# A vision-transformer layer with routed experts: TensorE's filler products on constants are taken out

**Profile.** The page is one execution under the profiler, slowest core; times in us unless marked ns, Lnnn a source line. Parts: engine busy times, 40 slices in busy tenths (PEclk is TensorE's granted clock), DMA queues, the critical chain, the costliest instruction groups (busy, mean ns, idle before and its releaser), DMA issues.

```text
span 118.0 us, 3422 instructions
## 1 busy us (share of the span) xinstructions
PE 100.7 (85%) x1333; PEld 82.1 (70%) x1333; DVE 65.9 (56%) x200; ACT 38.7 (33%) x89; POOL 26.9 (23%) x51
## 2 busy tenths in 40 slices
PE   6999987989999689899999999999973697699500
PEld 2467865768689678549999979789673677688300
DVE  0010777788989848669557897644352325344510
ACT  0031445959872604470354510603302200220000
POOL 5000394300000673200021111405014001400440
PEclk9999999999999999999999999999999999999996
DMA  3999499999999999999940000599999995100000
GB/s 61 362 324 397 125 352 441 439 428 444 439 416 415 425 296 276 400 422 433 428 178 6 8 0 7 108 373 380 419 324 411 376 429 228 37 6 6 6 32 29
DMA packets 6247, 31.52 MB, mean 267 GB/s; under 512 B 1599, under 2 KB 2898, under 8 KB 4692
## 3 DMA queue, kind: packets, MB, share of 16 engines
q1 hardware_dynamic: 4084, 28.62, 62.5%
q10 hardware_dynamic: 1856, 2.11, 5.0%
q0 software_dynamic: 288, 0.53, 1.2%
HBM read 30.73 MB, written 0.79 MB: 267 GB/s over the span
## 4 chain that ended last, share of the span: by engine, by line
issue 34%; PE 16%; DVE 15%; POOL 14%; DMA 7%; ACT 5%; ACTq 3%; POOLq 3%; DVEq 0%
DMA slots<-uv_wT_d 7%; PE bank L906 6%; POOL rstd L489 5%; PE bank L879 3%; POOL w_room L520 3%; POOL out L531 3%; PE bank L730 3%; ACTq L572 2%; DVE uT L987 2%; ACT w_room L587 2%; ACT uT L593 1%; POOL w_room L496 1%; POOLq L556 1%; DVE z L987 1%; DVE rotary L1061 1%
## 5 line engine op out<-in xcount | busy, mean ns | idle before, releaser
L906 PE MATMUL bank<-xc,slots 128*64 128x64 f32 x768 | 24.2, 222 | 4.1 <-DVE v L1215 3.5
L906 PEld LDWEIGHTS bank<-xc,slots 128*64 128x64 f32 x768 | 23.7, 138 | 5.1 <-issue 4.5
L937 PE MATMUL bank<-slots,v 128*64 128x256 f32 x192 | 21.8, 381 | 0.0
L671 ACT ACTIVATE v<-v 128x256 f32<-128x256 f32 x24 | 9.2, 417 | 30.3 <-DVE v L1215 30.3
L489 POOL TENSOR_TENSOR rstd<-vare,minus_half 128x1 f32<-128x1 f32 x14 | 8.5, 606 | 43.3 <-DVE vare L982 43.2
L937 PEld LDWEIGHTS bank<-slots,v 128*64 128x64 f32 x192 | 14.7, 137 | 4.9
L730 PE MATMUL bank<-w_room 128*128 128x512 f32 x54 | 13.6, 399 | 0.8 <-DVE w_room L1027 0.4
L698 PE MATMUL bank<-slots 128*128 128x256 f32 x48 | 12.3, 410 | 0.2 <-DMA slots<-embed_wT_d 0.2
L730 PEld LDWEIGHTS bank<-w_room 128*128 128x128 f32 x54 | 9.7, 188 | 3.5 <-issue 1.4
L698 PEld LDWEIGHTS bank<-slots 128*128 128x128 f32 x48 | 9.6, 206 | 3.1 <-DMA slots<-embed_wT_d 1.1
L1239 DVE SCALAR_TENSOR_TENSOR rotary<-bank,wt,rotary 128x256 f32<-128x256 f32 x6 | 2.9, 483 | 10.8 <-PE bank L937 10.8
(11 more groups left out here) (129 smaller groups left out, 135.0 us busy)
## 6 DMA issues: line engine op xcount, KB each, us to landing
slots<-expert_w_d SPq DMA_DIRECT2D x12, 2048.0 KB, 16.9
slots<-patchesT_d SPq DMA_DIRECT2D x6, 256.0 KB, 6.4
slots<-embed_wT_d ACTq DMA_DIRECT2D x6, 128.0 KB, 4.6
slots<-uv_wT_d ACTq DMA_DIRECT2D x1, 640.0 KB, 8.3
slots<-uv_wT_d SPq DMA_DIRECT2D x1, 512.0 KB, 4.3
slots<-o_wT_d SPq DMA_DIRECT2D x1, 512.0 KB, 4.8
rotary<-expert_b_d SPq DMA_DIRECT2D x2, 256.0 KB, 13.5
rows<-param_rows_d ACTq DMA_DIRECT2D x1, 384.0 KB, 8.3
```

Of the source, the lines that this page charges most:

```text
L671: act.activation(hid[:, p % 2, blocks, side(n)], hid[:, p % 2, blocks, side(n)], ACT.Relu)\
L906: mm = pe.matmul(hid_bank(n, c // 4)[at:at + P // 2, c % 4 * CHUNK:(c % 4 + 1) * CHUNK], w1(n % SLOTS)[:, k, c * P + at:c * P + at + P // ...
L937: mm = pe.matmul(yc_bank(p)[side(n), :], hid[:, p % 2, c, side(n)], w2((2 * p + n) % SLOTS)[:, c, :], start=(c == 0), stop=(c == DK - 1))
```

**Starting point.**

| what | value |
|---|---|
| median of 3 runs | 121.01 us (120.13 to 121.07) |
| the profiled execution, and its span | 119.74 us, 118.0 us |
| mean granted clock of TensorE | 0.99 |
| TensorE busy | 100.7 us (85% of the span) |
| VectorE busy | 65.9 us (56%) |
| ScalarE busy | 38.7 us (33%) |
| GpSimd busy | 26.9 us (23%) |
| products on ones | 22, 7.0 us busy in the page's sum |

**Computes.**

```python
h = einsum('bnf,of->bno', patches(x), W) + b + pos_emb      # 768 -> 256
xn = layernorm(h) * ln_w + ln_b
u, v, base = split(silu(xn @ uv_w.T + uv_b))                # 512, 512, 128
q, k = rope(base * gamma + beta)
att = square(relu(q @ k.T / sqrt(128) + bias[rel]))
h = layernorm(h + (u * (att @ v)) @ o_w.T + o_b + h)
probs = softmax(h @ gate_w.T)                               # 8 experts
e = argmax(probs)
y = relu(h @ w1[e] + b1[e]) @ w2[e] + b2[e]                 # 256 -> 1024 -> 256
out = layernorm(h + y * probs[e])
```

**Change tried.** The helper and all its calls go: seven products ahead of the embedding with the wait for the matrix of ones, four after tile 0's logits, two after tile 1's, five after the last logits, and four after the ranks. Everything else stays, and so does the matrix of ones, which the ranks use.

```diff
-WARMUP = 7
...
-            def keep_busy(times, free):
-                for _ in range(times):
-                    pe.matmul(free[:, :], ones[:, :], ones[:, :].unsqueeze(1).to_broadcast([P, 4, P]), start=True,
-                              stop=True)
-
-            pe.wait_ge(made_const, 1)
-            keep_busy(WARMUP, bank[5])
-
             for k in range(PHASE_K):
                 pe.wait_ge(in_x[k], 32)
...
             turn_h2(1)
             logits(0)
-            keep_busy(4, bank[5])
             turn_h2(2)
             logits(1)
-            keep_busy(2, bank[5])
             turn_h2(3)
             logits(2)
             logits(3)
-            keep_busy(5, bank[7])
...
             last.then_inc(rank_done, 1)
-            keep_busy(4, bank[0])
```

**Predicted.** The prediction took input arrival, a chain of short dependent steps through all engines, and VectorE's route chain as bounds. A later clock rise adds +0.6 to +1.5 us, likely +1.2, giving 122.3 us, range 121.0 to 124.6.

**After the run.** The edit cost 3.2% of the run time.

The kernel without the 22 products takes 124.06 us (median, 123.06 to 125.9) where the kernel before takes 120.51 us in the same comparison: a ratio of 1.032, 95% interval 1.027 to 1.038. So it is slower, by 3.2% where about 1% was forecast. The profiled execution took 124.61 us, its span is 122.9 us, and the mean granted clock is 0.94 instead of 0.99.

A forecast was written before the change was run, and what follows sets the result against it.

The forecast's parts named there:

- The step that failed: Around the logits: one chance in five that TensorE's clock falls, doubling the sort and part of the experts' start, +2 to +3 us.
- Nothing removed stood in the chain itself: Whole change: no removed product is in the bounding chain; they fill gaps or wait, so nothing is won directly.
- The front: Embedding's start: without the seven products the clock rises at 9 to 10 us, not about 7; likely +1.2 us.
- Slack: After tile 0's sum on VectorE: the only slack seen is TensorE's wait of 0.63 us at 17.97, on the same chain.
- Waits for transfers as a cushion: Embedding's start: transfers still landing hide a little of the loss; if they absorb it, the kernel ends at 121.0 us.
- The sum: Whole kernel: +0.6 to +1.5 us, likely +1.2, from the later clock rise, without the fall around the logits.

**Why the prediction had the direction right and the size wrong.**

**The main cause.** The kernel is slower mainly because the products around the ranks had kept TensorE's clock up through the stage that picks and sorts by expert (the gate's stage). With the fifteen late products alone taken out (the four, two, five and four around the logits and ranks), the kernel took 123.69 us beside 119.59, 2.9% slower (1.9 to 3.9), nearly all of the 3.2% of the whole change. In every trace with the clock at the upper level, the way from the first transpose of the tokens normalised after the attention to the experts' first product takes 14.04 us. Where the clock fell to 0.50 it takes 15.98 to 17.05 us. The sort's first 16 records alone go from 2.18 to 3.78 us. The timed runs show the same without a trace: the mean granted clock is 0.925 to 0.943 in all 13 executions of the kernel after, 0.965 to 0.987 in the 26 of the kernel before that were timed beside the experiments, 0.965 to 0.984 in 20 with only the seven front products gone, and 0.925 to 0.960 in 12 with the products around the ranks gone or narrowed to 8 columns.

**The step that failed.** The prediction gave a fall of the clock around the logits and ranks one chance in five, at a price of 2 to 3 us, and left it out of its sum, so that it stood only in the upper end of the range. The price was about right: 1.94 to 3.01 us of this stage in the four traces with a fall, though it lay in the sort and, in one trace, in the last logits, and not in the experts' start; the experts' first 128 records took 3.95 us before and after. The chance was not, since the clock fell in each of the four traces in which the products on both sides of the ranks were gone or narrowed to 8 columns. The argument for one in five was a slice of the page near 90 us, in which TensorE was 30% busy and the clock held. One slice of 2.95 us says nothing of a longer thin stretch. In the kernel after, TensorE was busy for 1.35, 1.17 and 1.01 of 2 us in three successive windows, and the clock fell in the last of them, at 53.5 us. No long gap was needed: in three of the four traces the fall came within the wait for the choice of the expert, which lasts 1.26 to 1.38 us, and in the fourth, with the fifteen late products gone, after waits of 0.75 us at most. Its moment also varies: with the four and two gone and the other nine kept, TensorE was busy for the same 3.33 of 4.81 us after the first transpose as in that fourth trace, and the clock held.

**Nothing removed stood in the chain itself, so nothing is won directly: right.** With the clock up, taking out the four and the two between the logits leaves the stage at 14.04 us, to the hundredth the value before, so the filler neither delayed a product nor won anything by its order. Narrowed to 8 columns but left in number and place, the 22 products gave 124.62 us beside 119.59. It is the streaming of columns that counted, not the number or place of the instructions.

**The front: right mechanism, wrong moment, and a size that came near partly by luck.** The prediction said that without the seven products in front the clock rises later, at 9 to 10 us instead of about 7, by 1.2 us of lost time. With those seven alone taken out the medians were 0.90 us (120.49 beside 119.59) and 1.17 us (121.19 beside 120.02) above the kernel before, the ratios 1.006 (1.002 to 1.010) and 1.005 (0.999 to 1.012). A late rise alone costs about 2%, and the ratios can leave such executions out; the medians take them in. So the size of the term was fair, at its upper side. But in none of the four traces without the seven at full width did the clock rise at 9 to 10 us. By the rates of the records (an estimate) it rose at 7.8 us in one, after some 3.5 us of products, and between 12 and 14 in three, after some eight or nine us. The moment differs from execution to execution of one program, and the term lies between the two cases. In two traces of this kernel the first 32 records after the position product took 8.93 and 7.17 us, and the first transpose came at 47.14 and 44.60 us, where four traces with the seven have 44.23 to 44.78. Slack did not absorb a late rise: in the later of the two the experts' first product, too, came 2.91 us later than in the kernel before. The Trainium skill, page "TensorE: Matmul & The Clock Gate", section "What's actually happening", says that the window of the clock's monitor is free-running and isn't reset when a kernel starts, so that the transition point varies by ±500 ns with where the first product lands. These two traces agree that it varies, but they lie some 5 us apart, and here the measurement decides. The trace of the kernel after is one of the late sort, which is why it shows 2.68 us lost in front and 1.94 in the gate's stage, while the timed runs put more than three quarters on the late products.

**Waits for transfers as a cushion: it is there, for the kernel with the seven.** In the trace with the fifteen late products gone, the eight first records took 2.33 us, and TensorE then waited for the patches (0.20 us at 10.33, 0.32 at 11.35). An early rise thus runs into the transfers, and what the seven products can give ends there.

**The sum.** Timed, the two halves give 0.6% and 2.9%, together 3.5%, and the whole change 3.2% (2.7 to 3.8). The late half is 3.5 us by the ratio and 4.10 by the medians, where the traces show 1.9 to 3.0 us by the experts' first product. A part of the rest lies behind it, in the experts' stage. In all five traces in which any of the late products were gone or narrowed, TensorE waited 2.4 to 2.9 us ahead of a block of 64 records, the clock fell once more within that wait or up to 0.4 us after it, and the block took 3.4 to 3.6 instead of 2.08 us. With all fifteen gone:

```profile
103.72 3.40 PE L902 MATMUL bank<-xc,slots 128*64 128x64 f32 x64 [2.86 <-DMA slots<-expert_w_d]
```

These five traces take 45.52 to 45.96 us from the experts' first product to the last group, the two with only the seven gone, without such a fall, 44.38 and 44.58. The trace of the kernel before has no such fall either and still 45.50, as TensorE stood still there for 0.62 and 0.90 us where no other trace has such a stop; so the pair of before and after hides this loss. Whether the change brings the second fall stays open. It came also with the nine products around the ranks kept (a wait of 2.47 us), and not with only the seven gone (waits of 2.54 and 2.58), so the wait alone does not decide it.

**What to carry to other kernels.**

Filler that is idle by the chain of waits can still carry the time: before such products go, look at the busy us of TensorE over several successive windows of the stretch, and at what the products behind it would cost at half speed (here 1.60 us for 16 records alone). Filler paid here where dependent single steps of another engine leave TensorE thin for long, just ahead of a dense stage on the critical path. The nine products after the last logits and after the ranks held the clock in the one trace without the six between the logits, and four timed runs gave 120.47 us beside 120.02; whether the six help in some executions is not shown. Judge a change at the start of a kernel by many timed runs, not by one trace, as the same program (without the seven front products) showed 44.60 and 47.14 us at the first transpose after the attention.

**What was unexpected of the hardware.**

The granted clock reads 1.00 at the start while TensorE runs at half speed: in the kernel before the seven first products took 0.453 us each (3.17 / 7), and the same shape later 0.255 us (1.02 / 4), with 1.00 in both stretches. At the start the lower level is seen only by durations. The fall in the gate's stage is in the records, as 0.50. It does not follow from TensorE's busy time alone: after the same 3.33 busy us in 4.81 the clock fell in one trace and held in another. The Trainium skill, page "TensorE: Matmul & The Clock Gate", section "What's actually happening", says that the throttled state is the default and that activity releases it; the slow first products agree with it.
